# Output projection and routing one token tile at a time, a fixed tile per expert with 31 looked-up tiles, and the shared expert as eight tiles of the experts' loop

### What does this kernel compute?

```python
x = resid + o @ wo                                   # o: 16 heads of 128
xn = rmsnorm(x, ln2_w)
probs = softmax(xn @ gate_w.T)                       # 32 experts
_, sel = top_k(probs + bias_e, 4)
rw = take_along_axis(probs, sel);  rw = rw / max(sum(rw), 1e-12)
# for each chosen expert e, with weight rw:
hmid = silu(xn @ weg[e]) * (xn @ weu[e]) * rw
moe_y = hmid @ wed[e]                                # summed over the 4 experts
shared = silu(xn @ wsg) * (xn @ wsu) @ wsd
out = x + moe_y + shared
```

### What does the change do?

The projection now runs tile by tile over eight tiles of 128 tokens, and the attention products left over, the transposes, the logits, the ranks and the products for the sources of earlier tiles are set between its products at given places (`between`). The scale of the second norm is taken out of the stored rows and put into the gate weights and the copy of the transposed tile. Each expert has one fixed tile, whose number is known when the program is built, for its first 128 tokens; what goes beyond 128 is put into 31 looked-up tiles, whose tables are made in pieces while the fixed tiles run. In a fixed tile the weights are the stationary operand of gate and up (eight instructions of 128 columns instead of four of 256), so the product comes out transposed and needs no transpose ahead of down. The shared expert becomes eight tiles of the same kind, four ahead of the experts' 63 tiles and four behind them. The loop is written out instead of looped over, the loads are issued at other places, and the warming products ahead of the last stage go from 40 to 24.

```diff
-MOE_TILES = TOK * K // P + E
+OVER = TOK * K // P - 1
+MOE_TILES = E + OVER
+SH = 4
+NM = MOE_TILES + NT
+OVER_AT = (SH + 9, SH + 26)
+
+
+WARM_START, WARM_FIRST_NORM, WARM_FIRST_COPY, WARM_COMBINE = 40, 16, 3, 24
...
+        def shared_tile(m):
+
+            if m < SH:
+                return m
+            return m - MOE_TILES if m >= SH + MOE_TILES else None
+
+        def over_tile(m):
+
+            n = m - SH - E
+            return n if 0 <= n < OVER else None
...
+            for i in range(NT - 1):
+                pool.wait_ge(rank_known, i + 1)
+                if i >= 2:
+                    pool.wait_ge(sources_filled, i - 1)
+                for k in range(K):
+                    last = nc.gpsimd.tensor_scalar(ring[:, i % 2, k, :], iota16[:], rank_k[:, i, k:k + 1],
+                                                   cst[:, C_TOK + i:C_TOK + i + 1], ALU.is_equal, ALU.mult)
+                last.then_inc(pool_lanes_ready, 1)
+
+            pool.wait_ge(sources_ready, 1)
...
+            def lanes(i):
+
+                dve.wait_ge(rank_known, i + 1)
+                dve.wait_ge(sources_filled, i - 1)
+                for k in range(K):
+                    last = nc.vector.tensor_scalar(ring[:, i % 2, k, :], iota16[:], rank_k[:, i, k:k + 1],
+                                                   cst[:, C_TOK + i:C_TOK + i + 1], ALU.is_equal, ALU.mult)
+                last.then_inc(lanes_ready, 1)
...
+            def hidden(m):
+                dve.wait_ge(tanh_done, m + 1)
+                g, u = ps[:, B_G[m % 2], 0:I], ps[:, B_G[m % 2], I:2 * I]
+                nc.vector.scalar_tensor_tensor(out=ga[:, m % 2], in0=th[:, m % 2], scalar=1.0, in1=g,
+                                               op0=ALU.add, op1=ALU.mult).then_inc(ga_made, 1)
+                dve.wait_ge(ga_made, m + 1)
+                n = over_tile(m)
+                if n is None:
+                    if m >= 2:
+                        dve.wait_ge(y_filled, m - 1)
+                    nc.vector.tensor_tensor(hmT[:, m % 2], ga[:, m % 2], u, ALU.mult).then_inc(h_made, 1)
+                else:
+                    if n >= 2:
+                        dve.wait_ge(h_filled, n - 1)
+                    nc.vector.tensor_tensor(hm[:, m % 2], ga[:, m % 2], u, ALU.mult).then_inc(h_made, 1)
...
+            for i in range(NT - 1):
+                residual(i)
+                if i:
+                    ranks(i - 1)
+                second_norm(i)
+                shift_logits(i)
+                normed(i)
+                choose(i)
+                add_up(i)
+            residual(NT - 1)
+            ranks(NT - 2)
+            second_norm(NT - 1)
+            shift_logits(NT - 1)
+            normed(NT - 1)
+            hidden(0)
+            choose(NT - 1)
+            hidden(1)
+            ranks(NT - 1)
+            lanes(NT - 1)
+            hidden(2)
+            dve.wait_ge(sources_filled, NT)
+            nc.vector.tensor_copy(src_i[:, 0], ps[:, B_SRC, 0:E]).then_inc(sources_ready, 1)
+            add_up(NT - 1)
+            hidden(3)
+            over = over_pieces()
+            next(over)
+            next(over)
             pieces = weights_pieces()
+            for m in range(SH, NM):
+                hidden(m)
+                if over_tile(m - 1) is not None:
+                    copy_h(m - 1)
+                if m >= SH + 2:
+                    next(over, None)
+                if m == OVER_AT[0] + 2:
+                    over_experts()
+                if m == OVER_AT[1] + 1:
+                    over_sources()
+                if m > OVER_AT[1] + 1:
                     next(pieces, None)
+                if shared_tile(m - 2) is not None and m - 2 >= SH:
+                    shared_add(m - 2)
+            for m in range(NM - 2, NM):
+                shared_add(m)
...
+            def project_o(t, between):
+
+                c, i = divmod(t, CT)
+                if t == 0:
+                    for job in jobs[-2:]:
+                        pe.wait_ge(*freed_by[job])
+                    pe.wait_ge(ld_wo, 16)
+                if t % 2 == 0:
+
+                    pe.wait_ge(o_copied, 4 if c == 0 else 6 + 2 * (i // 2))
+                if t >= 2:
+                    pe.wait_ge(residual_done, t - 1)
+                for h in range(HQ):
+                    last = nc.tensor.matmul(ps[:, B_WO[t % 2], 0:H], oT[:, h, i * P:(i + 1) * P], wo_sb[:, h, :],
+                                            start=(h == 0), stop=(h == HQ - 1))
+                    if h == HQ - 1:
+                        last.then_inc(wo_filled, 1)
+                    for step, *args in between.get(h, ()):
+                        step(*args)
...
+            def sources(i):
+
+                if i < NT - 1:
+                    pe.wait_ge(pool_lanes_ready, i + 1)
+                else:
+                    pe.wait_ge(lanes_ready, 1)
+                for k in range(K):
+                    last = nc.tensor.matmul(ps[:, B_SRC, 0:E], ring[:, i % 2, k, :], picked[:, i, k, :],
+                                            start=(i == 0 and k == 0), stop=(i == NT - 1 and k == K - 1))
+                last.then_inc(sources_filled, 1)
...
+            def gate_up(m):
+                pe.wait_ge(x_copied, m + 1)
+                if m >= 2:
+                    pe.wait_ge(h_made, m - 1)
+                n = m - SH
+                if n == 0:
+                    pe.wait_ge(ld_moe, 16 * 8)
+                y = ps[:, B_G[m % 2], 0:2 * I]
+                if over_tile(m) is not None:
+                    e = bass.ds(pe.snap(expert_reg[(n - E) % XB], min_val=0, max_val=E - 1), 1)
                     for hc in range(HC):
+                        last = nc.tensor.matmul(y, xgT[:, m % 2, hc, :], wgu_sb[:, e, hc].rearrange("p e m n -> p (e m n)"),
                                                 start=(hc == 0), stop=(hc == HC - 1))
+                else:
+                    for half in range(2):
+                        for hc in range(HC):
+                            w = wgu_sb[:, n, hc, half, :] if shared_tile(m) is None else (wsg_sb, wsu_sb)[half][:, hc, :]
+                            last = nc.tensor.matmul(y[:, half * I:(half + 1) * I], w, xgT[:, m % 2, hc, :],
+                                                    start=(hc == 0), stop=(hc == HC - 1))
+                last.then_inc(g_filled, 1)
...
-            project_o(0, 0, u=2)
-            project_o(0, 1, u=3)
-            project_o(1, 0)
-            transpose_second(0)
-            project_o(1, 1, between=router(0))
-            ranks(0)
-            shared_gate_up(0)
-            transpose_second(1)
-            for _ in router(1):
-                pass
-            shared_out(0)
-            ranks(1)
-            shared_gate_up(1)
...
+            project_o(0, {})
+            project_o(1, {5: [(transpose_h, 0)], 8: [(route, 0)], 10: [(attend, 2, 0)]})
+            project_o(2, {0: [(ranks, 0)], 3: [(transpose_h, 1)], 6: [(route, 1)], 10: [(attend, 3, 0)]})
+            project_o(3, {0: [(ranks, 1)], 3: [(transpose_h, 2)], 6: [(route, 2)], 8: [(attend, 2, 1)], 12: [(sources, 0)]})
+            project_o(4, {0: [(ranks, 2)], 3: [(transpose_h, 3)], 6: [(route, 3)], 10: [(attend, 3, 1)], 12: [(sources, 1)]})
+            project_o(5, {0: [(ranks, 3)], 3: [(transpose_h, 4)], 6: [(route, 4)], 8: [(sources, 2)]})
+            project_o(6, {0: [(ranks, 4)], 3: [(transpose_h, 5)], 6: [(route, 5)], 8: [(sources, 3)]})
+            project_o(7, {0: [(ranks, 5)], 2: [(transpose_h, 6)], 5: [(route, 6)], 8: [(sources, 4)], 14: [(ranks, 6)]})
+
+            transpose_x(0)
+            transpose_h(7)
+            gate_up(0)
+            route(7)
+            transpose_x(1)
+            transpose_x(2)
+            sources(5)
+            gate_up(1)
+            gate_up(2)
+            sources(6)
+            ranks(7)
+            transpose_x(3)
+            down(0)
+            sources(7)
+            gate_up(3)
+            down(1)
+            down(2)
+            count_experts()
+            down(3)
+            transpose_x(SH)
+            gate_up(SH)
+            transpose_x(SH + 1)
+            for m in range(SH + 1, NM):
+                if m + 1 < NM:
+                    transpose_x(m + 1)
+                load_expert(m)
+                gate_up(m)
+                if over_tile(m - 1) is not None:
+                    transpose_m(m - 1)
+                if m >= SH + 2:
+                    down(m - 2)
+                if m == OVER_AT[0]:
+                    turn_experts()
+                if 0 <= OVER_AT[1] - m < NT // 2:
+                    i = NT - 2 - 2 * (OVER_AT[1] - m)
+                    over_sources(i)
+                    over_sources(i + 1)
+            down(NM - 2)
+            down(NM - 1)
...
```

More of the change, by code:

```diff
@@ L403, in store_y @@
[L403 to L409, removed]
+            sp.dma_start(wed_sb[:, E_DOWN:E], wed[:, E_DOWN:E]).then_inc(ld_moe, 16)
+            for i in range(CT, NT):
+                store_x(i)
```

(176 more changed lines are left out.)

746 lines of the change are left out of this document (286 added, 460 removed).

### Where does the old version spend its time?

One profiled execution on the slowest core, in us unless ns is written; L12 is line 12 of the kernel. 1 busy time (PEld: TensorE's weight loads), 2 busy tenths in 40 slices (PEclk: granted clock), 3 DMA queues, 4 the chain that ended last, 5 costly groups with the idle time before them and its releaser, 6 DMA issues.

```text
span 399.7 us, 7397 instructions
## 1 busy us (share of the span) xinstructions
PE 373.2 (93%) x2344; PEld 255.3 (64%) x2345; DVE 214.2 (54%) x580; ACT 117.8 (29%) x335; POOL 170.3 (43%) x154
## 2 busy tenths in 40 slices
PE   8889999999999999999852999999999999889997
PEld 3444454544547888887522688878888765467774
DVE  2367347977766231235899244666544432365652
ACT  0321100123062422011100255555555553132322
POOL 2006534957670000000396755555555520777600
PEclk9999999999999999999867699999999999999999
DMA  5791000000004905600993345566558993334400
GB/s 164 239 364 28 1 2 0 2 2 1 2 2 119 293 14 210 264 0 0 287 314 111 94 144 159 150 161 159 160 150 138 133 135 102 105 111 126 132 29 28
DMA packets 24424, 46.28 MB, mean 116 GB/s; under 512 B 6224, under 2 KB 19024, under 8 KB 22992
## 3 DMA queue, kind: packets, MB, share of 16 engines
q1 hardware_dynamic: 17968, 32.65, 24.3%
q0 software_dynamic: 4704, 12.85, 15.9%
q10 hardware_dynamic: 1728, 0.46, 0.6%
HBM read 35.20 MB, written 10.75 MB: 115 GB/s over the span
## 4 chain that ended last, share of the span: by engine, by line
PE 76%; DMA 9%; DVE 9%; issue 2%; POOL 2%; ACT 1%; SPq 0%; DVEq 0%; POOLq 0%; ACTq 0%
PE ps L1111 16%; PE ps L1213 14%; PE ps L1351 14%; PE ps L1365 6%; PE ps L1332 4%; PE ps L1145 3%; PE ps L1429 3%; PE ps L1467 3%; DMA arena<-normed_tokens,src_i 3%; DMA arena<-wv 2%; PE ps L1193 2%; PE ps L1169 2%; PE ps L1358 2%; POOL arena L484 2%; PE ps L1449 2%
## 5 line engine op out<-in xcount | busy, mean ns | idle before, releaser
L473 POOL DMA_INDIRECT arena<-normed_tokens,src_i x64 | 60.4, 944 | 48.3 <-PE ps L1332 42.9
L1111 PE MATMUL ps<-xT,arena 128*128 128x512 f32 x160 | 70.9, 597 | 0.8 <-DMA arena<-wv 0.8
L447 POOL TENSOR_TENSOR arena<-arena 128x1024 f32<-128x1024 f32 x20 | 47.1, 2357 | 56.4 <-DVEq L740 56.3
L1351 PE MATMUL ps<-arena 128*128 x256 | 68.8, 392 | 0.0
L1213 PE MATMUL ps<-arena 128*128 128x256 f32 x256 | 58.6, 384 | 0.0
L1111 PEld LDWEIGHTS ps<-xT,arena 128*128 128x128 f32 x160 | 29.7, 190 | 36.8 <-issue 34.5
L1213 PEld LDWEIGHTS ps<-arena 128*128 128x128 f32 x256 | 47.5, 190 | 6.7 <-issue 0.2
L462 POOL TENSOR_SCALAR arena<-iota,lane_f,cst 128x128 f16<-128x128 f16 x20 | 18.3, 923 | 76.5 <-DVE lane_f L844 76.5
L1351 PEld LDWEIGHTS ps<-arena 128*128 128x128 f32 x256 | 44.6, 194 | 5.6
L971 DVE SCALAR_TENSOR_TENSOR arena<-arena,ps 128x128 f32<-128x128 f32 x64 | 18.4, 288 | 51.8 <-ACT arena L604 51.8
L484 POOL DMA_INDIRECT arena<-expert_out,slot_i x32 | 30.5, 954 | 23.8 <-DMA expert_out<-arena 14.3
(11 more groups left out here) (153 smaller groups left out, 457.2 us busy)
## 6 DMA issues: line engine op xcount, KB each, us to landing
expert_out<-arena SPq DMA_DIRECT2D x64, 128.0 KB, 2.3
arena<-weg SPq DMA_DIRECT2D x2, 2048.0 KB, 9.9
arena<-weu SPq DMA_DIRECT2D x2, 2048.0 KB, 17.0
arena<-wed SPq DMA_DIRECT2D x1, 4096.0 KB, 12.8
arena<-x SPq DMA_DIRECT2D x2, 1024.0 KB, 6.6
arena<-wq SPq DMA_DIRECT2D x1, 2048.0 KB, 8.7
arena<-wo SPq DMA_DIRECT2D x1, 2048.0 KB, 14.1
normed_tokens<-xs SPq DMA_DIRECT2D x2, 512.0 KB, 9.9
```

The source lines that it names most:

```text
L447: nc.gpsimd.tensor_tensor(dst, a, b, ALU.add).then_inc(rope_done, 1)
L473: pool.indirect_dma_start(out=xg[:, n % XB, :], out_offset=None, in_=xd, in_offset=bass.IndirectOffsetOnAxis(ap=src_i[:, n:n + 1], axis=0) ...
L1111: last = nc.tensor.matmul(slot(job)[:, e, :], w, xT[:, hc, c * CW:(c + 1) * CW], start=(hc == 0), stop=(hc == HC - 1))
L1351: last = nc.tensor.matmul(ps[:, g_bank + k % 2, 0:2 * I], xgT[:, k % 2, hc, :], w, start=(hc == 0), stop=(hc == HC - 1))
```

### How long did it take before?

| what | value |
|---|---|
| median of three runs | 400.7 us |
| profiled execution | 401.5 us, span 399.7 us |
| TensorE matmul busy | 373.2 us (93%) |
| VectorE busy | 214.2 us (54%) |
| GpSimd busy | 170.3 us (43%) |
| ScalarE busy | 117.8 us (29%) |
| shares of the chain that ended last | TensorE 76%, DMA 9%, VectorE 9% |
| mean granted clock of TensorE | 0.97 |

### What was expected?

TensorE bounds projection and loop, VectorE the stretch between; projection to 192 us, 12.5 chain, 4 clock, 67 tiles from 208.5 to 317, last stage from 323 for 53: 376 us, 366 to 391 in 8 of 10 cases.

### What happened to the run time?

The kernel now needs 4.5% less time.

The changed kernel takes 383.6 us (median of four runs, 382.2 to 384.8) against 401.2 us for the kernel before (median of four); the ratio is 0.955, with a 95% interval of 0.951 to 0.958. The table splits the difference of the two profiled spans.

The account below looks back on a forecast made before the run.

Parts of the forecast that it names:

- The place of the bound: Where the change acts: TensorE bounds the projection and the experts' loop, VectorE the stretch between them (busy 4.71 and 4.19 of 5 us).
- Projection and chain: Projection takes in routing, ending about 4 us later, at 192; then last tile's routing, lanes and first gather take 12.5 us.
- strongest way to be slower: In the projection: eight tiles each stall TensorE 4 us on VectorE's chain, costing over 30 us, near 408 us; slower 0.06.
- The clock: After the idle part between projection and loop: 4 us added for a lowered clock.
- The loop: Experts' loop: 67 tiles at 1.62 us, 108.5 us in all, from near 208.5 us to near 317 us.
- the gap to be won: Ahead of the old loop: 43.8 us between the projection's end and 231.7 us, where a full-speed loop would have started.
- The end: After the loop: 24 warming products take 5.3 us, with a wait the last stage starts near 323 and takes 53 us.
- The sum: Whole kernel: last stage starting near 323 us and taking 53 us gives 376 us.

### Why was the prediction right, and where its sum was off?

**Main cause.** The time between the projection's end and the first gathered tile fell from 35.4 to 12.8 us, and these 22.6 us are more than the whole gain (the span of the profiled execution fell by 19.3 us). Before, VectorE was busy for 27.8 of the first 34.3 us of it, with a row of small operations one behind another: second norm, logits, choice, ranks, tables, lanes. Its timeline in the kernel before shows the row: ranks of the first half, choice and ranks of the second, a table step of each half, and the sources, for which GpSimd waits before it gathers the first tile's rows (start us, length us):

```profile
195.09 0.69 DVE L841 TENSOR_REDUCE rank_k<-tmp_ke 128x16 f32<-128x512 f32 x1
...
201.53 0.88 DVE L813 TENSOR_TENSOR picked<-cst,top_f 128x512 f32<-128x512 f32 x1
...
205.77 0.69 DVE L841 TENSOR_REDUCE rank_k<-tmp_ke 128x16 f32<-128x512 f32 x1
...
211.28 1.22 DVE L879 TENSOR_TENSOR arena<-iota,tile_f 128x1024 f16<-128x1024 f16 x1
...
215.85 1.22 DVE L879 TENSOR_TENSOR arena<-iota,tile_f 128x1024 f16<-128x1024 f16 x1
...
218.93 0.22 DVE L891 CAST src_i<-ps 128x64 int32<-128x64 f32 x1
```

The change takes this row out of the gap by two means. Routing goes tile by tile between the projection's products, and the tables are only needed for the looked-up tiles, 32 tiles later. Each of the two is needed: the changed kernel with the tables put back ahead of the loop took 402.1 us, its first gathered tile 18.4 us later; with the routing of three tiles put back behind the projection it took 399.9 us, its first gathered tile 16.2 us later. The two losses don't add up to a split of the gain, since neither run is a part of the old kernel: with routing by single tiles, a row of operations per tile follows the projection where the old kernel ran one for four tiles, and in both runs the granted clock between projection and first gathered tile was lower than in the changed kernel (0.71 and 0.73 in the mean instead of 1.00). The norm's scale, the places of the loads and the written-out loop were not tried by themselves.

The Trainium skill, "VectorE: DVE Perf Modes", section "The TRN2 errata — SBUF-src ops pay a fixed extra latency per instruction", says that an operation that reads SBUF pays a fixed extra cost per instruction, whatever its size. The trace agrees: in the rank steps of the kernel before an operation on 128x16 elements took 0.17 us and one on 128x512 took 0.69 us, 32 times the elements for four times the time.

**The place of the bound (right).** The prediction took VectorE as the bound of the gap and TensorE as the bound around it. Two runs on the kernel before bear that out. With TensorE kept busy by products of zeros the granted clock stayed at 1.00 in the gap and the first gathered tile started at 223.27 us instead of 223.07, at 402.9 us in all. With the shared expert left out it started at 222.53 us. So neither the clock nor the shared expert's products made the gap by themselves; both at once were not tried, and without the shared expert the clock was lower still (0.59 in the mean), which held up the second half's logits by 1.65 us.

**Projection and chain (right).** It put the end of the projection at 192 us and the chain behind it at 12.5 us; measured were 192.56 and 12.8 us. It gave no working for either figure, nor for the 4 us that the routing would add to the projection (4.2 measured), so that they fit this closely is in part luck. Its strongest way to be slower, TensorE stalling between the projection's products, didn't happen: TensorE was busy for all 67.63 us of it.

**The clock (missed).** It added 4 us for a lowered clock after the gap. The granted clock was 1.00 in the gap and behind it. TensorE was busy for 9.01 of 12.79 us there, and its longest wait was 1.42 us; the old gap had idle stretches of 3 to 4 us and a clock of 0.73 in the mean. The Trainium skill, "TensorE: Matmul & The Clock Gate", section "What's actually happening", names two levels, 1.2 and 2.4 GHz; the trace agrees, with 0.50 of full speed from 200 to 205 us and from 215 to 220 us before and 1.00 in the projection.

**The loop (mis-sized).** It priced 67 tiles at 1.62 us, 108.5 us; they took 114.7 us. The price of a tile was good: 1.55 us for the 36 fixed and shared ones, 1.63 us for the 31 looked-up ones, 106.3 us in all. Three things were left out: steps longer than that between 222 and 245 us, about 4.4 us by the starts of the transposes, of which 3.1 us are waits for gathered rows while the loads for the last stage run; four groups of products for the tables, 0.24 us each; and the emptying of the loop, 4.7 us from the last transpose to the last product where one step is 1.55, so 3.2 us. The old loop had a part of such extra steps as well: its 64 tiles took 112.3 us, not the 103.7 us that the prediction reckoned with. So 8.6 us of the 43.8 us that it called the gap to be won were the loop's own time, and only the rest, some 35 us, was the gap. With the loads cut into pieces the waits for gathered rows in that stretch fell from 3.1 to 1.8 us and the time was 382.5 us against 383.6, no difference that can be told, so the size of the loads explains a part of the waits at most.

**The end (right in size, not in its working).** It gave 6 us from the loop's end to the last stage, which it took from the shorter row of warming products, and 53 us instead of 54 for that stage, for the rows gathered behind the last shared tiles. Measured were 6.4 and 54.0 us: the stage itself got no shorter, and what the shared tiles give lies ahead of it. GpSimd gathers the experts' rows back when their last store has landed. Its first such gather before, and then after the change (start us, length us; in brackets how long it waited, and for what):

```profile
338.57 0.94 POOL L484 DMA_INDIRECT arena<-expert_out,slot_i  x1 [14.31 <-DMA expert_out<-arena]
```

```profile
319.33 0.94 POOL L544 DMA_INDIRECT arena<-expert_out,slot_i  x1 [15.38 <-DMA expert_out<-arena]
```

The last stage started 7.1 us behind this gather both times. Before, the gather came 3.2 us behind the loop's end (335.41 us); after, 0.7 us ahead of it (320.03 us), since four shared tiles follow the experts' last tile. These 3.9 us are the 3.8 us gained. The fewer warming products are a condition of it and no gain by themselves: with 24 instead of 40 the kernel before took 403.1 us, and the products saved became waiting (4.33 us instead of 0.85); in the changed kernel 40 of them would have kept TensorE busy until about 329.4 us, by an estimate from their 8.79 us, where the last stage started at 326.45.

**The sum.** 376 us was forecast as the time, but its terms add up to a span; the span was 380.4 us. The loop gave 6.2 us more, the last stage 1 us and the wait ahead of it 0.4 us, the clock and the chain 3.2 us less (205.35 instead of 208.5 us). So the two largest errors, the loop and the clock, partly cancelled. The other 3.2 us to 383.6 us are the time of an execution beside its span (382.2 beside 380.4) and the spread of the runs.

### What carries over to other kernels?

Look for a part of the kernel where the bounding engine has long waits, between two parts where it is full, and see which engine's row of small operations fills it; that row is worth moving under the full stretch ahead, in pieces, as far as its inputs allow. What is needed only for rare cases (here the lists beyond 128 tokens) can be worked out later, when the common case has a place that is known beforehand. Here all of the row had to go: with the tables put back ahead of the loop (402.1 us), or the routing of three of eight tiles put back behind the projection (399.9 us), the gain was gone. A loop's price is its step times its count, and also its emptying and the transfers that are put under it.

### What did the runs show of the hardware?

With eight weight loads and products of 128 columns, a float32 tile's gate and up took 0.89 us from start to start (212.90 to 213.79), against 0.87 us for four of 256 columns before the transpose that they make needless (310.71 to 311.58): by these times the weight loads hid behind products half as long. And work left out did not make the whole faster: without the shared expert the kernel before took 406.0 us (two executions) instead of 402.0, with a granted clock of 0.949 in the mean of its profiled execution instead of 0.97; the loss lay ahead of and in the last stage, not in the gap. In the kernel before with and without the shared expert, and in the changed kernel, the last stage started 7.1 us behind GpSimd's first gather of the experts' rows.
